# Working out the experts' tiles and first rows inside the attention blocks, and ranking tokens with seven bf16 products

## What was changed

Picks and the two matrices of rank become bf16 (0 and 1 are exact in it), and rank takes 7 products instead of 15 for each group. Finding owners and first rows moves from the experts' block to the end of the attention block, as do the register loads, which become one load for each engine, without run-time checks. The exponentials for the next layer's decay table (raise_powers, ACT) and the negation ahead of them move from layer 0's experts into its attention block. SyncE fetches two tiles ahead of the copies of the bias rows, in place of four. ScalarE loads the sigmoid's table at the start of layer 0's experts. Layer 1's attention gets the same calls as layer 0's, apart from those for the decay table.

```diff
-        pick_all = shared.sb("pick_all", [P, TILES, E])
+        pick_all = shared.sb("pick_all", [P, TILES, E], BF16)
...
             @block.sync
             def _(sp):
                 weights.fetch(sp)
+                weights.load_starts(sp)
...
+                weights.load_owners(pe, mybir.EngineType.PE)
...
+                next_params.raise_powers(nc, m, act, weights.powers)
+                weights.load_owners(act, mybir.EngineType.Activation)
...
-                    nc.vector.tensor_scalar(weights.base[:, :], c("experts"), float(TOKENS), None, ALU.mult)
+                    weights.set_up(dve)
+                    next_params.negate(nc, dve)
...
+                weights.find_tiles(dve, ch)
+                weights.load_owners(dve, mybir.EngineType.DVE)
...
     def rank(self, pe, bank, pick_all, g):
 
-        c, at = self.m.c, g * GT
+        at, before, ones = g * GT, self.before16[:, :], self.ones16[:, :]
         whole = lambda a, b: pick_all[:, a:b, :]
         matmul = self.nc.tensor.matmul
-        matmul(bank[:, 0:GT * E], c("before"), whole(at, at + GT), start=True, stop=False, skip_group_check=True)
-        for n in range(1, GT):
-            matmul(bank[:, n * E:GT * E], c("ones"), whole(at, at + GT - n), start=False, stop=(n == GT - 1), skip_group_check=True)
-        for n in range(GT):
-            last = matmul(bank[:, GT * E:(GT + 1) * E], c("ones"), whole(at + n, at + n + 1), start=(n == 0), stop=(n == GT - 1), skip_group_check=True)
-        last.then_inc(self.ranked, 1)
+        matmul(bank[:, 0:E], before, whole(at, at + 1), start=True, stop=True, skip_group_check=True)
+        matmul(bank[:, E:(GT + 1) * E], ones, whole(at, at + GT), start=True, stop=False, skip_group_check=True)
+        for n in range(2, GT + 1):
+            matmul(bank[:, n * E:(GT + 1) * E], ones, whole(at, at + GT + 1 - n), start=False, stop=False, skip_group_check=True)
+        matmul(bank[:, E:GT * E], before, whole(at + 1, at + GT), start=False, stop=True, skip_group_check=True).then_inc(self.ranked, 1)
...
+    def set_up(self, dve):
+
+        nc, c = self.nc, self.m.c
+        nc.vector.tensor_scalar(self.base[:, :], c("experts"), float(TOKENS), None, ALU.mult)
+        nc.vector.tensor_copy(self.before16[:, :], c("before"))
+        nc.vector.memset(self.ones16[:, :], 1.0)
+
+    def find_tiles(self, dve, ch):
+
+        nc, c = self.nc, self.m.c
+        over, need, upto, end, shift, past, shifts = self.over, self.need, self.upto, self.end, self.shift, self.past, self.shifts
+        by_slot = lambda t: t.unsqueeze(1).broadcast_to([P, SLOT_TILES, E])
+        dve.wait_ge(self.counted, GROUPS)
+        ch.link(nc.vector.tensor_tensor(over[:, :, :], self.base[:, :].unsqueeze(2).broadcast_to([P, E, 16]),
+                                        c("tile_starts").rearrange("p (e k) -> p e k", e=E), ALU.is_gt))
+        ch.link(nc.vector.tensor_reduce(need[:, :], over[:, :, :], X, ALU.add))
+        nc.vector.tensor_scalar(shift[:, :], need[:, :], -float(P), float(TOKENS), ALU.mult, ALU.add)
+        ch.link(nc.vector.tensor_tensor(upto[:, :, :], need[:, :].unsqueeze(1).broadcast_to([P, E, E]),
+                                        c("expert_upto").rearrange("p (e k) -> p e k", e=E), ALU.mult))
+        ch.link(nc.vector.tensor_reduce(end[:, :], upto[:, :, :], X, ALU.add))
+        ch.link(nc.vector.tensor_tensor(past[:, :, :], c("slots").unsqueeze(2).broadcast_to([P, SLOT_TILES, E]), by_slot(end[:, :]), ALU.is_ge))
+        ch.link(nc.vector.tensor_reduce(self.owner_f[:, :], past[:, :, :], X, ALU.add))
+        ch.link(nc.vector.tensor_scalar(self.owner_f[:, :], self.owner_f[:, :], float(E - 1), None, ALU.min))
+        nc.vector.tensor_copy(self.owner[:, :], self.owner_f[:, :]).then_inc(self.owned, 1)
+        ch.link(nc.vector.tensor_tensor(shifts[:, :, :], past[:, :, :], by_slot(shift[:, :]), ALU.mult))
+        ch.link(nc.vector.tensor_reduce(self.first_f[:, :], shifts[:, :, :], X, ALU.add))
+        ch.link(nc.vector.scalar_tensor_tensor(self.first_f[:, :], c("slots"), float(P), self.first_f[:, :], ALU.mult, ALU.add))
+        nc.vector.tensor_copy(self.first[:, :], self.first_f[:, :]).then_inc(self.found, 1)
+
+    def load_owners(self, program, engine):
+
+        program.wait_ge(self.owned, 1)
+        _, values = self.nc.values_load_multi_w_load_instructions(
+            self.owner[0:1, :], engines=[engine], min_val=0, max_val=E - 1,
+            skip_runtime_bounds_check_because="a count of experts passed, held to E - 1 by a minimum")
+        self.owners[engine] = values
+
+    def load_starts(self, sp):
+
+        sp.wait_ge(self.found, 1)
+        _, self.starts = self.nc.values_load_multi_w_load_instructions(
+            self.first[0:1, :], engines=[mybir.EngineType.SP], min_val=0, max_val=REGION_ROWS - P,
+            skip_runtime_bounds_check_because="128 j plus whole regions less the tiles used, within the rows for any counts that sum to TOKENS")
...
-        class Owners:
-
-
-            def __init__(self, engine, program):
-                self.engine, self.found = engine, []
-                program.wait_ge(owned, 1)
-
-            def load(self, many):
-                at = len(self.found)
-                _, more = nc.values_load_multi_w_load_instructions(owner[0:1, at:at + many], engines=[self.engine], min_val=0, max_val=E - 1)
-                self.found += list(more)
-
-            def of(self, j):
-                return self.found[j]
...
-                sp.wait_ge(found, 1)
-                at = 0
-                for many in (4, 5, 7, 7):
-                    _, starts = nc.values_load_multi_w_load_instructions(first[0:1, at:at + many], engines=[mybir.EngineType.SP],
-                                                                         min_val=0, max_val=REGION_ROWS - P)
-                    if at == 0:
-                        sp.wait_ge(weights.scattered, 16 * TILES)
-                    for j in range(many):
-                        sp.dma_start(x_all[:, at + j, :], slots_in[bass.ds(starts[j], P), :]).then_inc(x_here[at + j], 16)
-                    if at == 0:
+                sp.wait_ge(weights.scattered, 16 * TILES)
+                for j in range(SLOT_TILES):
+                    sp.dma_start(x_all[:, j, :], slots_in[bass.ds(weights.starts[j], P), :]).then_inc(x_here[j], 16)
+                    if j == 1:
                         split_bias()
-                    at += many
...
-                owners = Owners(mybir.EngineType.PE, pe)
-                owners.load(SLOT_TILES)
...
-                    down, who = banks[6 + j % 2][:, 0:P], owners.of(j)
+                    down, who = banks[6 + j % 2][:, 0:P], owners[mybir.EngineType.PE][j]
...
-                if next_params:
-                    next_params.raise_powers(nc, m, act, powers)
-                owners = Owners(mybir.EngineType.Activation, act)
-                owners.load(4)
+                if layer == 0:
+                    nc.scalar.preload_act_table_set("sigmoid_and_others")
                 act.wait_ge(weights.loaded, weights.loads * 16)
                 stage(0)
-                owners.load(SLOT_TILES - 4)
...
-                def find_tiles():
...
                 def split_bias():
-                    nc.vector.memset(ones16[:, :], 1.0)
...
-                find_tiles()
                 split_bias()
-                owners = Owners(mybir.EngineType.DVE, dve)
-                owners.load(SLOT_TILES)
...
```

More of the change, by code:

```diff
@@ L257, in build_program @@
             weights = ExpertWeights(nc, io, shared, weights_ctx, 0)
-            layer0_attention(nc, io, shared, attention0, weights, x1_all, res_all, h_all, pick_all)
+            layer0_attention(nc, io, shared, attention0, attention1, weights, x1_all, res_all, h_all, pick_all)
             experts(nc, io, shared, 0, weights, h_all, pick_all, Norm(res_all, x1_all, res_all), attention1)
@@ L950, in finish, with layer0_attention @@
         return last
-def layer0_attention(nc, io, m, params, weights, x1_all, res_all, h_all, pick_all):
+def layer0_attention(nc, io, m, params, next_params, weights, x1_all, res_all, h_all, pick_all):
     banks, c, psum = m.banks, m.c, m.psum
@@ L1535, in __init__ @@
         self.slot_f, self.slot = s.sb("slot_f", [P, GT]), s.sb("slot", [P, TILES], I32)
+        self.ones16, self.before16 = s.sb("ones16", [P, P], BF16), s.sb("before16", [P, P], BF16)
+        self.over, self.need = s.sb("over", [P, E, 16]), s.sb("need", [P, E])
+        self.upto, self.end, self.shift = s.sb("upto", [P, E, E]), s.sb("end", [P, E]), s.sb("shift", [P, E])
+        self.past, self.shifts = s.sb("past", [P, SLOT_TILES, E]), s.sb("shifts", [P, SLOT_TILES, E])
+        self.owner_f, self.owner = s.sb("owner_f", [P, SLOT_TILES]), s.sb("owner", [P, SLOT_TILES], I32)
+        self.first_f, self.first = s.sb("first_f", [P, SLOT_TILES]), s.sb("first", [P, SLOT_TILES], I32)
+        self.powers = s.sb("powers", [P, H1, 3 * P]) if layer == 0 else None
```

(18 more changed lines are left out.)

## The computation

```python
# layer 0, after its attention (x is 2048 tokens x 128)
h2 = rmsnorm(x, ln2_w)
top1 = argmax(h2 @ Wr + br)                     # one of 8 experts
u = h2 @ W1[top1] + b1[top1]                    # 128 -> 512
y = (u[:256] * sigmoid(u[256:])) @ W2[top1] + b2[top1]
x = layernorm(x_before + x + y)
# layer 1, after its retention attention
idx = argmax(softmax(x @ Wr + br)); gate = max(softmax(x @ Wr + br))
xn = layernorm(x) * ln_g + ln_b
y = (relu(xn @ W1[idx] + b1[idx]) @ W2[idx] + b2[idx]) * gate
```

## Baseline

| | before |
|---|---|
| median of 3 runs | 897.0 us (895.25 to 898.4) |
| profiled execution | 899.92 us, span 898.0 us |
| PE busy | 595.8 us (66%), 10122 matmuls |
| DVE / ACT / POOL busy | 405.9 / 342.3 / 240.2 us |
| granted TensorE clock, mean | 0.787 of full speed |

### One profiled run, no edit

One profiled execution on the slowest core, in us unless ns is written; L12 is line 12 of the kernel. 1 busy time (PEld: TensorE's weight loads), 2 busy tenths in 40 slices (PEclk: granted clock), 3 DMA queues, 4 the chain that ended last, 5 costly groups with the idle time before them and its releaser, 6 DMA issues. The chain is left out here.

```text
span 898.0 us, 25054 instructions
## 1 busy us (share of the span) xinstructions
PE 595.8 (66%) x10122; PEld 441.5 (49%) x10122; DVE 405.9 (45%) x1382; ACT 342.3 (38%) x784; POOL 240.2 (27%) x291
## 2 busy tenths in 40 slices
PE   4995656756775772488878851691488877734970
PEld 2454645654244332355556541691156666634970
DVE  2667703321315636442544342266346756424545
ACT  2254110102332432355646512471158867202531
POOL 0003306930100000322123223175001124550554
PEclk9999855665887895799989955696589988555995
DMA  8920000000000000940000000212690000002213
GB/s 180 145 47 3 4 4 4 5 4 4 1 2 3 1 0 2 341 199 1 1 1 14 4 9 30 70 46 65 209 377 2 2 2 7 17 27 48 58 34 93
DMA packets 48848, 46.40 MB, mean 52 GB/s; under 512 B 24512, under 2 KB 41216, under 8 KB 48736
## 3 DMA queue, kind: packets, MB, share of 16 engines
q1 hardware_dynamic: 44704, 37.99, 15.5%
q0 software_dynamic: 2496, 5.13, 1.8%
q10 hardware_dynamic: 1536, 1.69, 0.6%
HBM read 20.68 MB, written 24.11 MB: 50 GB/s over the span
## 5 line engine op out<-in xcount | busy, mean ns | idle before, releaser
L1188 ACT ACTIVATE attn_probs<-psum,attn_bound 128x768 f32<-128x768 f32 x64 | 55.8, 898 | 57.8 <-PE psum L1043 57.8
L387 PE MATMUL psum<-mixer_br,mixer_at 32*32 32x64 f32 (+1 forms) x2560 | 49.3, 241 | 29.4 <-issue 29.4
L387 PEld LDWEIGHTS psum<-mixer_br,mixer_at 32*32 32x32 f32 x2560 | 44.6, 133 | 32.6 <-issue 32.6
L1696 PE MATMUL psum<-moe_x_t,moe_w_now 128*128 128x128 f32 x368 | 54.9, 297 | 2.5 <-DVE moe_x_t L1800 2.5
L1674 POOL DMA_INDIRECT expert_out<-moe_y_all,moe_row x46 | 44.8, 974 | 42.0 <-DVE moe_y_all L1819 31.3
L1696 PEld LDWEIGHTS psum<-moe_x_t,moe_w_now 128*128 128x128 f32 x368 | 49.6, 209 | 4.3 <-DVE moe_x_t L1800 3.9
L2061 ACT ACTIVATE attn_scores<-attn_scores,attn_minus_top 128x128 f32<-128x128 f32 (+1 forms) x128 | 47.8, 455 | 6.3 <-DVE attn_minus_top L2262 6.3
L2257 DVE CUSTOM_DVE_ANT_0 attn_scores<-psum,attn_params_decay 128x128 f32<-128x128 f32 (+1 forms) x128 | 38.0, 353 | 23.4 <-PE psum L1915 23.3
L1686 PE MATMUL psum<-cst,moe_x_all 128*128 128x128 f32 x46 | 13.8, 309 | 44.1 <-issue 44.1
L1710 PE MATMUL psum<-weights_w,moe_hid 128*128 x276 | 38.9, 278 | 0.8 <-DVE moe_y_all L1819 0.8
L2055 ACT COPY attn_probs_t<-psum 128x384 f32<-128x384 f32 x64 | 27.6, 481 | 27.2 <-PE psum L1925 27.2
(11 more groups left out here) (405 smaller groups left out, 1556.7 us busy)
## 6 DMA issues: line engine op xcount, KB each, us to landing
sorted<-empty SPq DMA_DIRECT2D x18, 967.5 KB, 13.6
project_tri<-taps_padded SPq DMA_DIRECT2D x4, 1024.0 KB, 16.2
weights_w<-experts_W SPq DMA_DIRECT2D x2, 2048.0 KB, 9.4
moe_x_all<-sorted SPq DMA_DIRECT2D x46, 64.5 KB, 1.9
x_all<-x SPq DMA_DIRECT2D x4, 256.0 KB, 8.0
x_all<-expert_out SPq DMA_DIRECT2D x4, 256.0 KB, 4.3
res_all<-expert_out SPq DMA_DIRECT2D x4, 256.0 KB, 3.7
out<-x_all SPq DMA_DIRECT2D x4, 256.0 KB, 2.3
```

Source lines behind the costliest of these rows:

```text
L387: last = nc.tensor.matmul(level(b)[hs, n, cols], at[hs, b * SCH + n, :], br[hs, b * SCH + n, cols], start=True, stop=True)
L1188: nc.scalar.activation(probs[:, N % SLOTS, :, :], psum[:, 2 * (N % 2):2 * (N % 2) + 2, 0:SC], ACT.Exp, bias=bound[:, 2:3], scale=float(HD0 ...
L1696: last = nc.tensor.matmul(banks[2 + 2 * (j % 2) + n // 2][:, (n % 2) * P:(n % 2 + 1) * P], w1_now[j % 2][:, n * P:(n + 1) * P], x_t[j % 2] ...
```

## Measured

New time over old: 0.9624, so faster.

| | before | changed kernel |
|---|---|---|
| median of four runs | 896.12 us (893.62 to 898.4) | 863.77 us (860.08 to 865.55) |
| ratio to before | | 0.9624, 95% interval 0.9583 to 0.9664 |
| profiled execution | 899.92 us, span 898.0 us | 860.08 us, span 858.2 us |
| PE busy | 595.8 us, 10122 matmuls | 571.5 us, 10042 matmuls |
| granted TensorE clock, mean | 0.787 | 0.803 |

The kernel is 32.4 us faster; the forecast was about 27 us less, 870 us with a range of 861 to 879. The two profiled executions lie 39.8 us apart, because that of before took 3.8 us more than its median and that of the changed kernel 3.7 us less.

A forecast was written before the change was run, and what follows sets the result against it. The prediction took TensorE's 22 us idle chain at each attention-to-experts boundary as the bound; 12.5 us (layer 0) + 11.3 (layer 1) + 4 (attention ranks) - 0.5 (set-up) = 27 us gave 870 us, between 861 and 879.

The forecast's parts named there:

- 12.5 + 11.3 = 23.8 us: Forecast gains at the attention-to-experts boundaries: 12.5 us in layer 0, 11.3 us in layer 1, which loses more to bias rows.
- 6.8 us of each chain were checks: Between TensorE's register load and first expert transpose: 6.8 us read as 23 run-time checks, which the change removes.
- the rival: Boundary: 6.8 us are instruction fetches, and loads hold attention's block open; 897 us or little above; chances 0.025 same, 0.015 slower.
- the landing of the first tile: Start of experts: about 2 us, formerly hidden under the checks, comes into the chain and reduces the gain.
- finding owners and loading would leave the chain: At the boundary: 3.5 us of finding owners and 2.2 us of register loading now run beside the scatters.
- the block still waits for the scatters: End of attention: scatters still have to be issued before the block ends, though owners and loads run beside them.
- The last ranks: Before the boundary: seven products for 15 save at least 2.0 us by count, so scatters end about 2 us earlier.
- the term for ranks of earlier groups inside attention: In attention: shorter ranks, over 2 us each, count in part where ScalarE waits for scores; about 4 us over both layers.
- The set-up's cost: At set-up: two more VectorE operations and the negation cost some 0.5 us.
- the third tile behind the bias rows: Experts' start: third tile's fetch and bias rows queue behind VectorE's bias splitting; first expert products may lose 1 us.

## Review

### Why the prediction was right, and where its sum was wrong

**The main cause.** TensorE stood idle for 22 us at each boundary between attention and experts, behind a chain: rank products, scatters, meeting of the engines, finding each tile's expert, register loads, run-time checks of the loaded numbers. The change cut that chain. From the last pick to the first product on expert tiles it was 26.0 us in layer 0 and 25.9 us in layer 1, and is 12.3 and 13.7 us: 26.0 us less together. The forecast had 12.5 + 11.3 = 23.8 us. The shorter rank products inside attention give most of the rest of the 32.4 us.

**That 6.8 us of each chain were checks was right.** The kernel before without the checks, and nothing else changed, took 890.2 us against 904.2 us on its chip, 14.0 us less, and the first transpose came 5.8 us after finding owners began in place of 12.5. The trace of the kernel before has 23 pairs of register arithmetic and test on TensorE in that stretch, from 560.5 to 567.1 us. So the rival, that they were fetches of instructions, falls away. What then limited the start was the landing of the first tile.

**That finding owners and loading would leave the chain was right.** With the bf16 products and no checks, but owners still found and loaded in the experts' block, the kernel took 874.1 us; with that work moved beside the scatters 865.6 us, 8.5 us less, some 4 us either way. The first transpose comes 2.0 us after the block opens instead of 5.9. That is 3.9 and 3.7 us at the two boundaries, where the forecast's terms (finding owners and loading, less the landing of the first tile) make 3.7. Moving does not hide everything: with the checks kept but moved, the kernel took 875.9 us where the kernel before took 904.2, about 5.3 us more than without them by the ratios; its blocks opened 4.8 and 3.2 us later, 1.1 to 1.2 us after VectorE's last check.

**That the block still waits for the scatters was right in layer 0 and layer 1.** It opens 3.05 to 3.4 us after the last scatter's end, as before, in every trace but that with the moved checks.

**The last ranks were sized too low.** The forecast gave 2 us for seven products in place of fifteen, "by count alone". The counts were wrong: the code has six in place of eight, and the trace 6 matmuls in place of 16, since each fp32 product stands in it as two. VectorE's wait for them fell from 3.74 to 0.50 us, 3.2 us. Layer 1 kept only about 1.9 us of it, since GpSimd was still issuing the scatters of the group before.

**The step that failed was the term for ranks of earlier groups inside attention:** "over 2 us each, count in part: about 4 us over both layers". It measured 13.2 us. In the kernel before with the bf16 products alone (887.3 us against 904.2, 16.9 us less) the boundaries gave 5.0 us and the attention stretches 9.0 + 4.2 us. With the fp32 products put back the changed kernel lost 12.6 us. A rank's products are 1.6 us shorter where the granted clock is 1.00 (1.95 against 0.30 us) and 3.1 to 3.3 us where it is 0.50. At layer 0's second rank, where the clock was 1.00 throughout, the stretch from its pick to the next is 0.9 us shorter (30.3 against 31.2 us): there they do count in part. At layer 0's first rank it is 4.4 to 6.8 us shorter (36.8 against 41.2 to 43.6 us), more than the products themselves, and that the forecast left out. With the fp32 products the granted clock was 0.50 for 6.8, 10.2 and 13.7 us of that stretch in three traces, and the score products behind the rank took 1.67 us in place of 0.94 in the kernel before; with the bf16 products it stayed at 1.00 in all five. An estimate, from a line through the 41.2 and 43.6 us at 6.8 and 13.7 us of low clock: the products make about 2 us there, and the clock 2.4 to 4.8 us. Why the clock falls stays open. The same idle stretch of 2.16 us stands before the rank in all of them, and in two of the three traces the clock had fallen 0.2 to 0.6 us before the first product of the rank began. The Trainium skill, in "TensorE: Matmul & The Clock Gate", section "Part 1: The HAM clock gate", has a clock of two levels, 1.2 and 2.4 GHz, set by how busy the engine has been of late; the trace agrees on the two levels, with granted clocks of 0.50 and 1.00 in these stretches, and what set the level here no run shows.

**The set-up's cost was sized too low.** The forecast was 0.5 us for a few VectorE operations. With the bf16 products attention 0 takes 3.0 us more in every trace with the move (178.4 to 178.5 us in three, against 175.4 in two without it). Up to the first pick it is 2.2 us of this, and the other 0.9 us come after the third. The operations themselves are not it: TensorE's first product comes 3.5 us after the block's first instruction either way. The 2.2 us go with the clock, at 0.50, 0.61 and 0.93 in the first three windows of 15 us, against 0.61, 0.74 and 1.00. With the fp32 products the low clock at the first rank differs from trace to trace, and the whole stretch is 185.7 us with the move against 183.4 and 185.3 without. Why the clock rises later with the move was not tried and stays open.

**That the third tile behind the bias rows may lose 1 us** is not shown; layer 0's sum of 12.5 us left it out, layer 1's 11.3 us held a little over it. In layer 1 two of the traces with the move have 79.1 us for the experts and the other two 77.2 and 77.3, against 77.3 to 77.8 without it. In layer 0 the experts' stretch is rather shorter with the move, 65.6 to 66.8 us against 66.9 to 68.9 without it, with the sigmoid's table loaded ahead.

Predicted sum: 23.8 + 4 - 0.5 = 27 us. In the terms that the traces give it is 26.0 at the boundaries, and 13.2 - 3.0 = 10.2 us in attention, about 36 us, against 32.4 us in the medians; two traces of the changed kernel differ by 3.6 us in the mixer alone (355.2 and 358.8 us), which nothing here touches. So the chain at the boundaries was understood. That the total came within 6.2 us is in part luck: 9.2 us too little for the ranks in attention and 2.5 us too little for the set-up have opposite signs.

### What to carry to other kernels

When an engine's idle time ends with "issue", look for uncounted instructions on it: register loads and their run-time checks were 9 us of a 22 us wait, and they stand in the profile's list of the instructions of the load's line. They can be moved beside work that the block must wait for anyway, or dropped where the values are bounded by construction. Size a small product in the middle of a bound stream by its time at the clock that is granted there, and look at the clock of the stream behind it too: here shrinking 0/1 counting products paid more inside attention (13.2 us) than at the boundary they were meant for (5.0 us). Count matmuls in the trace as well as in the source: here eight fp32 products stood there as sixteen. A gain at a boundary is limited by the next thing there, here the landing of the first tile, 2.0 us after the block opens.

### What the runs showed of the hardware that was not expected

- A register load of 23 values took 2.0 to 2.6 us on TensorE, ScalarE and VectorE. The checks of 23 values took 6.6 us on TensorE (0.29 us each), 5.5 us on ScalarE, 5.9 us on SyncE and 6.7 us on VectorE, in the traces of the kernel before and of the changed kernel with checks.
- Eight fp32 products of 8 to 32 columns, sixteen matmuls in the trace, took 3.4 to 3.6 us at a granted clock of 0.50 and 1.95 us at 1.00; six bf16 products took about 0.3 us from the first one's start to the last one's end, at full clock (455.15 to 455.45) as at half clock (533.99 to 534.30).
- At layer 0's first rank the granted clock fell to 0.50 in all three traces with the fp32 products, in two of them 0.23 and 0.57 us before these began, and stayed at 1.00 in all five with the bf16 products, after the same idle stretch of 2.16 us.
- The kernels in which work had been moved to the end of attention 0's block had a later rise of the clock at that block's start, with the same 12 products before it, in four traces out of four; with the bf16 products the whole stretch was 3.0 us longer, in three out of three.
- An attention block was followed by the next block 3.05 to 3.4 us after GpSimd's last scatter, but 1.1 to 1.2 us after VectorE's last check where that came later.
